# Second layer of a two-layer transformer block: tiles in group order, one keep per tile, values laid out with the batch innermost

## What was changed

Tiles are numbered in group order: tile k holds group k // 8, all eight samples of a group one after the other, half by half for routing (`token_tile`). One matmul gives queries, keys, knots and logits (414 columns) in one bank and one VectorE instruction keeps them; the values have a matmul and a bank of their own, and ScalarE copies them, scaled, to `vT`, with the sample (batch) as the innermost axis; their bias goes through Wo into the output bias. VectorE's stream has group 0's scores between the keeps, and group 0's positions ahead of the choice for the second half. On TensorE shared units go between pairs of projections from the third block on; units 12 to 15 are moved between the two halves of the routed steps. The product buffers get their own memory, `xgT` has one buffer for two, `yg` two for three, and the places of the attention's steps among the routed ones change.

```diff
-    RX, RY = 4, 3
+    RX, RY = 4, 2
+    LATE = 12
-    qkv = sb("qkv_all", [P, NTILE, 3 * P])
-    dl = sb("dl_all", [P, NTILE, SD])
+    QK = 2 * P
+    qkd = sb("qkd_all", [P, NTILE, QK + SD])
+    qkv, dl = qkd[:, :, 0:QK], qkd[:, :, QK:QK + SD]
+    vT = sb("vT_all", [P, NT, P, NB])
...
-    xgT = sb("xgT", [P, 2, NTOK])
+    xgT = sb("xgT", [P, NTOK])
...
-    prod = [sb("prod", [P, at])[:, :], early[:, 0:at]]
+    prod = [sb(f"prod{k}", [P, at])[:, :] for k in range(2)]
...
-    pj_bank = [misc, [banks[:, 2, :], banks[:, 3, :]]]
+    pj_bank, vj_bank = [banks[:, 6, :], banks[:, 2, :]], [banks[:, 7, :], banks[:, 3, :]]
...
+    def token_tile(k):
+        return (k // QUAD % 2 * HB + k % QUAD) * NT + k // NB

     def group(t, g, lo, hi):
-        return t[:, :, :].rearrange("p (s g) c -> p g s c", g=NT)[:, g, :, lo:hi]
+        return t[:, g * NB:(g + 1) * NB, lo:hi]

     def weights_values(g, s):
-        return lg[...], group(qkv, g, 2 * P, 3 * P).rearrange("p t (h d) -> p h d t", h=H)
+        return lg[...], vT[:, g, :, :].rearrange("p (h d) t -> p h d t", h=H)
...
             # VectorE
             def keep_projections(b, t):
                 k = b * NT + t
-                of = pj_bank[k % 2]
+                i = token_tile(k)
                 v.wait_ge(pj_full, k + 1)
-                v.scalar_tensor_tensor(qkv[:, k, :], of[0][:, 0:3 * P], back[:, k:k + 1], bqkv[:, :], ALU.mult, ALU.add)
-                v.scalar_tensor_tensor(dl[:, k, :], of[1][:, 0:SD], back[:, k:k + 1], bside[:, :], ALU.mult, ALU.add)\
+                v.scalar_tensor_tensor(qkd[:, k, :], pj_bank[k % 2][:, 0:QK + SD], back[:, i:i + 1], b_in, ALU.mult, ALU.add)\
                     .then_inc(pj_free, 1)
...
-                for b in range(NB):
-                    for t in range(NT):
-                        keep_projections(b, t)
-                        if b > HB and t == 0:
-                            add_shared(b - HB - 1)
-                    if b == HB - 1:
-                        logits(0)
-                    if b == HB:
-                        choose(0)
-                    if b == HB + 1:
-                        dispatch(0)
-                add_shared(HB - 1)
-                logits(1)
-                scores(0, 0, 2)
-                choose(1)
-                add_shared(HB)
-                add_shared(HB + 1)
-                dispatch(1)
+                for b in range(2):
+                    keep(b)
+                output_bias()
+                for s in range(4):
+                    scores(0, s, s + 1)
+                    keep(2 + s // 2, s % 2 * 2, s % 2 * 2 + 2)
+                logits(0)
+                add_shared(0)
+                scores(0, 4, 5)
+                keep(4, 0, 2)
+                choose(0)
+                scores(0, 5, 6)
+                keep(4, 2, 4)
+                add_shared(1)
+                dispatch(0)
+                for s in range(6, 8):
+                    scores(0, s, s + 1)
+                    keep(5, s % 2 * 2, s % 2 * 2 + 2)
+                add_shared(2)
+                keep(6)
+                keep(7)
+                logits(1)
+                add_shared(3)
+                positions(0)
+                choose(1)
+                scores(1, 0, 1)
+                add_shared(4)
+                scores(1, 1, 2)
+                dispatch(1)
+                add_shared(5)

             def attend():
-                scores(0, 2, 4)
-                add_shared(HB + 2)
-                scores(0, 4, 6)
-                add_shared(HB + 3)
-                scores(0, 6, 8)
                 for g in range(NT):
                     more = g + 1 < NT
-                    positions(g)
-                    if more:
-                        scores(g + 1, 0, 2)
+                    if g > 0:
+                        positions(g)
+                        if g == 1:
+                            add_shared(6)
+                        if more:
+                            scores(g + 1, 0, 2)
+                        if g == 1:
+                            add_shared(7)
                     slopes(g)
...
             # ScalarE
+            def keep_values(b):
+                act.wait_ge(vj_full, b + 1)
+                for t in range(NT):
+                    k = b * NT + t
+                    i = token_tile(k)
+                    last = act.activation(vT[:, k // NB, :, k % NB], vj_bank[b % 2][:, t * P:(t + 1) * P], ACT.Copy, scale=back[:, i:i + 1])
+                last.then_inc(vj_free, 1)
...
-            for n in range(2 * GROUPS):
+            for u in range(NS // 2, LATE):
+                silu(u)
+            make_ramps(0)
+            for n in range(GROUPS):
                 routed(n)
...
+            for u in range(LATE, NS):
+                silu(u)
+                if u == LATE + 1:
                     make_ramps(1)
+            for n in range(GROUPS, 2 * GROUPS):
+                routed(n)
...
+                if n == GROUPS + 10:
+                    make_ramps(2)
...
             # TensorE
             def project(b, t):
-                mm(of[0][:, 0:3 * P], x, wqkv[:, :])
-                mm(of[1][:, 0:SD], x, wside[:, :]).then_inc(pj_full, 1)
+                mm(pj_bank[k % 2][:, 0:QK + SD], x, w_in).then_inc(pj_full, 1)
...
+                last = mm(vj_bank[b % 2][:, t * P:(t + 1) * P], x, wv)
...
-            for n in range(2 * GROUPS):
+            for n in range(GROUPS):
                 routed(n)
+                if n == 6:
+                    attention_out(0, 0)
                 if n == 10:
-                    attention_out(0, 0)
-                if n == 12:
                     attention_out(0, 1)
+            shared_up(LATE)
+            for u in range(LATE, NS):
+                if u + 1 < NS:
+                    shared_up(u + 1)
+                shared_down(u)
+            for n in range(GROUPS, 2 * GROUPS):
+                routed(n)
+                if n == GROUPS + 4:
                     attention_out(1, 0)
+                if n == GROUPS + 8:
                     attention_out(1, 1)
```

More of the change, by code:

```diff
@@ L1173, in second_layer @@
     GROUPS = (BLOCKS + QUAD - 1) // QUAD
[L1174 removed]
+    RX, RY = 4, 2
+    LATE = 12
     hT_all = sb("hT_all", [P, NTILE * P])
     rows = sb("rows", [P, NTILE, XW])
[L1178 to L1179 removed]
+    QK = 2 * P
+    qkd = sb("qkd_all", [P, NTILE, QK + SD])
+    qkv, dl = qkd[:, :, 0:QK], qkd[:, :, QK:QK + SD]
+    vT = sb("vT_all", [P, NT, P, NB])
     gate = sb("gate", [P, HTILE, NRT])
     chosen = sb("chosen", [P, HTILE, NRT])
[L1182 to L1184 removed]
+    early = sb("early", [P, 2 * (QK + SD) + P])
+    w_in, b_in, wv = early[:, 0:QK + SD], early[:, QK + SD:2 * (QK + SD)], early[:, 2 * (QK + SD):]
+    wqk, wside, bqk, bside = w_in[:, 0:QK], w_in[:, QK:], b_in[:, 0:QK], b_in[:, QK:]
+    bvc = sb("bvc", [P, 1])
     bqc = sb("bqc", [P, 1])
@@ L1245, in second_layer @@
     xh_ready, t_full, hT_kept = sem("xh_ready"), sem("t_full"), sem("hT_kept")
-    pj_full, pj_free = sem("pj_full2"), sem("pj_free2")
+    pj_full, pj_free, vj_full, vj_free = sem("pj_full2"), sem("pj_free2"), sem("vj_full"), sem("vj_free")
+    bo_full, bo_ready = sem("bo_full"), sem("bo_ready")
     ld_ready, lex_ready, chosen_ready = sem("ld_ready"), sem("lex_ready"), sem("chosen_ready")
@@ L1261, in second_layer @@
     out_done = sem("out_done")
-    NW, NC = 7, 2
+    NW, NC = 8, 3
     def tok(t, b, at=0, n=NTOK):
@@ L1271, in shared_done @@
     def shared_done(u):
-        return u + 1
+        return u + 1 if u < LATE else GROUPS + u + 1
     def routed_done(n):
-        return NS + n + 1
+        return (LATE if n < GROUPS else NS) + n + 1
     def shared_bank(u):
@@ L1311, in weights_values @@
     def weights_values(g, s):
-        return lg[:, s, :, None, :].broadcast_to([P, H, HD, NB]), group(qkv, g, 2 * P, 3 * P).rearrange("p t (h d) -> p h d t", h=H)
+        return lg[:, s, :, None, :].broadcast_to([P, H, HD, NB]), vT[:, g, :, :].rearrange("p (h d) t -> p h d t", h=H)
     with nc.Block() as block:
@@ L1317, in _ @@
         def _(sp):
-            for dst, name in ((wqT, "wqT"), (bqc, "bqc"), (pe_rows, "pe_rows"), (blockm, "blockm"), (wqkv, "wqkv1")):
+            for dst, name in ((wqT, "wqT"), (bqc, "bqc"), (pe_rows, "pe_rows"), (blockm, "blockm")):
                 sp.dma_start(dst[:, :], m[name + "_d"]).then_inc(w_loaded, 16)
+            sp.dma_start(wqk, m["wqkv1_d"][:, 0:QK]).then_inc(w_loaded, 16)
+            sp.dma_start(wv, m["wqkv1_d"][:, QK:]).then_inc(w_loaded, 16)
             sp.dma_start(wside[:, ND:SD], m["router_d"]).then_inc(w_loaded, 16)
-            sp.dma_start(bqkv[:, :], m["bqkv_d"].broadcast_to([P, 3 * P])).then_inc(w_loaded, 16)
+            sp.dma_start(bqk, m["bqkv_d"][:, 0:QK].broadcast_to([P, QK])).then_inc(w_loaded, 16)
+            sp.dma_start(bvc[:, :], m["bqkv_d"][:, QK:].rearrange("o p -> p o")).then_inc(c_loaded, 16)
             sp.dma_start(bo[:, :], m["bo_d"]).then_inc(c_loaded, 16)
```

(173 more changed lines are left out.)

16 lines of the change are left out of this document (7 added, 9 removed).

## What the kernel has to compute

```python
xn = _layernorm(x)
q, k, v = split_heads(xn @ Wq + bq), split_heads(xn @ Wk + bk), split_heads(xn @ Wv + bv)
logits = einsum('hbsd,hbtd->hbst', q, k) * scale          # s, t: the 8 samples
gates = sigmoid(logits)
pos = minimum(cumsum from the right(gates), 124)
logits = logits + interpolate(q @ pos_emb, pos)           # knots: q at whole positions
out = einsum('hbst,hbtd->hbsd', softmax(logits), v) @ Wo + bo

gates = softmax(xf @ router_w)                            # top 2 of 14, renormalised
routed = sum over e of gate_e * (silu(rms(xf)*rw_e @ W1_e) @ W2_e)
x = x + out + routed + shared experts
```

## The kernel as it stood

| | |
|---|---|
| time, median of 3 runs | 1143.56 us (1140.23 to 1146.02) |
| the profiled execution | 1136.91 us, span 1135.2 us |
| busy over the span: TensorE / VectorE / ScalarE / GpSimd | 907.2 / 861.6 / 662.5 / 407.6 us |
| second layer, 701 to 1131 us: the same | 265.17 / 327.47 / 171.24 / 188.76 us |
| granted TensorE clock, mean of the span | 0.903 |

### One profiled run, no edit

One profiled execution on the slowest core, in us unless ns is written; L12 is line 12 of the kernel. 1 busy time (PEld: TensorE's weight loads), 2 busy tenths in 40 slices (PEclk: granted clock), 3 DMA queues, 4 the chain that ended last, 5 costly groups with the idle time before them and its releaser, 6 DMA issues. The chain is left out here.

```text
span 1135.2 us, 16627 instructions
## 1 busy us (share of the span) xinstructions
PE 907.2 (80%) x4902; PEld 524.1 (46%) x4902; DVE 861.6 (76%) x1911; ACT 662.5 (58%) x1438; POOL 407.6 (36%) x349
## 2 busy tenths in 40 slices
PE   3899999997999999999999995987988877850102
PEld 2677777764233333333333332665657757740101
DVE  6677776777888888888888861644574897899987
ACT  4888888852477777767777775511217837741120
POOL 5587877774500000000000000005646038828840
PEclk9999999998799999999999998898989978975555
DMA  4333331422423232322223100001214224512211
GB/s 141 76 71 65 71 71 29 93 52 91 104 44 58 44 66 42 52 44 43 43 44 60 28 1 20 1 1 33 60 46 118 76 70 87 117 39 30 28 16 74
DMA packets 80176, 63.84 MB, mean 56 GB/s; under 512 B 7954, under 2 KB 76512, under 8 KB 79840
## 3 DMA queue, kind: packets, MB, share of 16 engines
q1 hardware_dynamic: 68832, 54.45, 21.6%
q0 software_dynamic: 11264, 8.43, 4.2%
HBM read 37.81 MB, written 24.46 MB: 55 GB/s over the span
## 5 line engine op out<-in xcount | busy, mean ns | idle before, releaser
L905 DVE TENSOR_REDUCE mx<-banks 128x1 f32<-128x512 f32 x492 | 310.7, 684 | 53.7 <-PE banks L1026 52.4
L985 ACT ACTIVATE probs<-banks 128x512 f32<-128x512 f32 x512 | 273.5, 601 | 117.4 <-PE banks L1026 117.2
L1026 PE MATMUL banks<-ks,qs 74*128 74x512 bf16 x492 | 194.0, 397 | 1.9 <-DVE identb L895 1.4
L1026 PE MATMUL banks<-qs,ks 74*128 74x512 bf16 x512 | 192.4, 383 | 2.6 <-ACT probs L985 2.4
L1391 POOL DMA_INDIRECT x_all<-ys,index x64 | 121.7, 1901 | 92.6 <-DMA ys<-yg 70.4
L1026 PE MATMUL banks<-probs,vw 128*32 128x512 f32 x1024 | 137.2, 608 | 14.2 <-ACT oT L991 12.5
L541 ACT ACTIVATE w<-banks,C 128x128 f32<-128x128 f32 x384 | 109.9, 374 | 49.7 <-PE banks L621 48.9
L1026 PEld LDWEIGHTS banks<-ks,qs 74*128 74x128 bf16 x492 | 48.0, 98 | 154.5 <-DVE mx L905 119.1
L875 POOL COPY vw<-v_all 128x512 f32<-128x512 f32 (+1 forms) x8 | 4.9, 614 | 292.4 <-PE banks L1026 290.9
L1378 POOL DMA_INDIRECT xs<-rows,index x64 | 65.1, 1018 | 106.3 <-DVE gate_hi L1502 87.4
L314 POOL TENSOR_TENSOR w<-w 128x512 f32<-128x512 f32 x64 | 82.1, 1283 | 49.7 <-ACT w L541 43.6
(11 more groups left out here) (240 smaller groups left out, 1785.8 us busy)
## 6 DMA issues: line engine op xcount, KB each, us to landing
ks<-qk_parts SPq DMA_DIRECT2D x48, 192.0 KB
qs<-qk_parts SPq DMA_DIRECT2D x144, 64.0 KB
qk_parts<-split SPq DMA_DIRECT2D x48, 128.0 KB, 2.4
xs<-zrow SPq DMA_DIRECT2D x10, 580.5 KB, 7.5
xg<-xs SPq DMA_DIRECT2D x22, 258.0 KB, 3.4
ys<-yg SPq DMA_DIRECT2D x22, 256.0 KB, 2.4
w<-in_w SPq DMA_DIRECT2D x2, 2048.0 KB, 10.5
x_all<-in_x SPq DMA_DIRECT2D x8, 256.0 KB, 6.0
```

The source lines that it names most:

```text
L905: v.tensor_reduce(mx[:, o, u:u + 1], s_bank[slot(par, o, u)], AX.X, ALU.max).then_inc(s_free, 1)
L985: act.activation(probs[:, s % 2, j, :], e_bank[slot(par, o, s * QUAD + j)], ACT.Exp, scale=SCALE).then_inc(exp_done, 1)
L1026: return nc.tensor.matmul(out, lhsT, rhs, start=start, stop=stop)
```

## Expected

VectorE's attention of the last two groups was taken to set the end; 22 us (values' product) + 10 (keeps) + 23 (group 0's moved work) = 55 us less, new waits and vanished idle time cancelling, gave 1088 us, between 1063 and 1113 us.

## Timing with the edit

Run time went down by 4.6%.

The changed kernel takes 1092.67 us (median of 4 runs, 1089.2 to 1093.11) against 1144.79 us: a ratio of 0.954 (95% interval 0.950 to 0.958), 52 us less. The profiled execution has a span of 1087.5 us. The first layer, whose code is the same, ended at 702.6 us in the profile before and at 708.2 us in that after; over all kernels here it moves by up to 8.5 us between executions. So the traces are compared by the second layer alone, from its first statistics to the end of the span: 432.6 us before, 379.3 us after, 53.3 us less. Two parts of it behave differently: a *head*, to the first product of VectorE with the ramps of group 2 (318.4 us before, 275.7 after), and the *tail* from there to the end (114.2 and 103.6 us).

The account below looks back on a forecast made before the run.

Parts of the forecast that it names:

- The projections end little earlier: Projection stage: TensorE has the same columns, busy 33 of 35 us around 800 us, so projections end little earlier.
- The values' product saves 22 us, all on VectorE's chain: VectorE's product of weights and values: batch innermost takes it from 1911 to 1220 ns, 32 x 0.69 = 22 us.
- The single keep, 10 us: VectorE's keeps: two per tile (616 and 372 ns) become one of about 650 ns; 11 us, counted as 10.
- Group 0's work moved into idle time, 23 us: VectorE: group 0's eight scores (19 us) and positions (4 us) move into idle gaps, 23 us.
- 17 us that the prediction counted ahead of group 0's positions: VectorE's idle time before the first positions, 17 us, one of the gaps to take group 0's work.
- New waits and vanished idle time cancel: VectorE's new waits (group 1's shared addition, ramps of groups 1 and 2 behind routed work) cancel against idle time that goes.
- the predicted 32 and 23: VectorE: 22 us less from the values' product plus 10 from the keeps; 23 us of group 0's work moved into gaps.
- The way to slower: VectorE waits 13.2 us per group and 5 us at each of eight shared additions: 1172 us; chance of slower 0.04.

## Afterwards

### Why the prediction was right in the sum and wrong in its terms

The measured 1092.7 us lie within 5 us of the predicted 1088 us, but that is luck in good part: the sum came right from terms that were off on both sides. Predicted were 22 us from the layout of the values, 10 us from the single keep, 23 us from group 0's earlier work and next to nothing from earlier projections; the runs show 11 to 17 us, nothing, 14 us, and 21 to 24 us from the projections.

**What made the kernel faster.** The largest share of the 52 us comes from the stage of projections and shared experts. With the tiles in group order, projections paired with shared units and ScalarE copying the values, but with the old layout of the values, the old place of group 0's scores, two keeps and no shared units late among the routed steps, the kernel took 1119.0 us against 1143.2 us before: 24 us less, 21 us of it within the second layer as profiled. In the old order VectorE worked through the choice and the dispatch of experts ahead of shared additions that TensorE needed. TensorE waited 13.4 us for these in three waits, and its work took 8.5 us longer, mostly behind such waits, where 16 matmuls took 3.54 us for 2.05. In that kernel these waits were gone, and the first routed step began 125.0 us behind the start of the layer for 147.8. Which of the three parts that this kernel keeps (group order, pairing, ScalarE's copy) does most was not separated, and smaller edits to banks, buffers and the output bias stand in it too. That VectorE's order there puts the first two shared additions ahead of the choice and the dispatch speaks for the order, and is argued, not shown. The smaller work of VectorE's keeps, which ScalarE's copy allows, is likely the lesser part: a third keep for the values in the old kernel, 9.4 us more work, went with a stage 3.5 us longer, so the 4 us less in the kernel of 1119.0 us would be worth some 1.5 us (an estimate from these figures). The rest of the gain is the layout of the values (11 to 17 us) and the earlier work of group 0 (14 us).

**The projections end little earlier: the step that failed.** The prediction held that the projections would end little earlier, as TensorE has the same columns to do and 33.16 us of work in the 35 us around 800 us; it took the whole stage as full. A neighbouring stretch, 735 to 780 us, has 35.29 us of work in 45, and a granted clock of 0.90. After the change the same length has 42.03 us of work at a clock of 1.00. So the stage held idle time and slow matmuls, and the 22.8 us by which it became shorter, up to the first routed step, with the layout, the scores, the keeps and the late units as before, were put at nothing.

The Trainium skill, TensorE: Matmul & The Clock Gate, section "What's actually happening", says that the throttled state is the default and that activity releases it. The 3.54 us for 2.05 behind a wait of 3.46 us, at a granted clock of 0.62, agree.

**The values' product saves 22 us, all on VectorE's chain: mechanism right, size wrong.** The product fell from 1911 to 1222 ns as forecast, 22.7 us of work. With the sample put outside again the changed kernel lost 10.6 us of time (15.9 us in its profiled layer); with the layout alone the old kernel gained 14.8 us (16.7 us in its layer). Only the tail, from VectorE's first product with the ramps of group 2 on, gives its share in full: it takes 114.2 us with the stride and 103.6 us without in each of the eight kernels profiled, 10.6 us for 16 products. Of what groups 0 and 1 save, part is lost ahead of the tail: with the sample outside, the layer up to the tail grew by 5.3 us for some 12 us of work, and a wait of 4.97 us for ScalarE ahead of group 1's positions was gone. That it is the stride itself, and not how far it reaches, the runs show too: 1911 ns with the samples' tiles apart as before, 1925 ns with a step of 128 elements.

The Trainium skill, Advanced Engine Details and Errata, section "SBUF Cachelines", says that a different line of 16 bytes at each access costs time and that at least two hits on a line are needed to absorb the latency. The 1911 and 1925 ns with the stride, for 1222 ns without, agree.

**The single keep, 10 us: nothing.** Each keep fell to 645 ns as forecast, but with the two keeps put back the kernel took 1087.3 us, no more than with one: VectorE waits for TensorE there, 16.0 us ahead of the keeps with one and 12.5 us with two, so part of the work saved becomes waiting.

**Group 0's work moved into idle time, 23 us: about 14 us.** With it put back the kernel took 1106.4 us. TensorE then waited 12.1 us for group 0 at its place among the routed steps, and that delay was handed on. Of the 17 us that the prediction counted ahead of group 0's positions, only 13.2 us stood there; 4.0 us stood ahead of group 1's.

**New waits and vanished idle time cancel: the waits came, their balance was a guess.** They came where the prediction put them: 18.15 us for a shared addition in group 1 and 14.36 us for the ramps of group 2 behind the routed steps. Counted on VectorE alone the sum looks right: its busy time in the layer fell by 29.9 us and its idle time by 23.4 us, close to the predicted 32 and 23. Such a count doesn't tell the causes, as the idle time also fell because TensorE's projections came sooner. Nor are the two waits a store that takes up any work: with the old layout of the values they measured 19.92 and 12.52 us, as long in sum. With the layout, the keeps and group 0's scores as before, moving the four shared units and the attention's steps back as well left the layer as long as it was (411.6 us for 412.7); in the final order this was not tried.

**The way to slower** that the prediction named would have needed waits of 13 us in every group and 5 us at every shared addition. Two waits were that long; no other wait of VectorE in the attention or for a shared addition was above 5.1 us.

### What to carry to other kernels

An engine that is full in one stretch need not be full in the stage: read every stretch, and where a short wait recurs, count the slower matmuls behind it too. Work saved on the engine that ends the kernel counted in full only behind its last long wait for another engine; ahead of that point undo one part at a time, for savings there turn into waiting. When engines wait for each other in turn, idle time is no slack to be filled: a delay on one comes back as a wait on the next.

### What the runs showed of the hardware that was not expected

A multiply of 128 x 1024 float32 elements on VectorE took 1222 ns with both operands' innermost step at one element, 1911 ns with one operand's at 1536 elements and 1925 ns with it at 128 elements: the distance made next to no difference. ScalarE felt the layout the other way round, and less: its copies of 128 columns took 481 ns into every eighth element and 368 ns into neighbouring ones by the mean of their records, and 10.1 and 9.1 us of busy time for all 32, as the records overlap. Three waits of TensorE for VectorE, of 13.4 us in all, went with some 7 us of slower matmuls right behind them in a stage of 148 us; behind the one of 3.46 us, 16 matmuls took 3.54 us for 2.05.
